# Cross-attention and feed-forward on one core: feed-forward matmuls in smaller pieces between the attention rounds

## The edit

In steps 1 to 7 the feed-forward stands in other places of TensorE's order. Pieces 3 to 7 of the first product no longer alternate with the row-score units but stand between the maxima's transposition and the third column-score round; the second product is issued in ranges of its 8 inner chunks, between column scores, values, transpositions and projections. Three row-score units of a block are issued in the step before (two before). The projection now precedes the query products. ScalarE's two feed-forward operations become two calls (`hidden`, `hidden_full`), placed among the exponentials; VectorE's order follows. The norm's correction becomes three fused operations instead of four, and the negated mean is no longer made. Keys and values are rebuilt once for each sequence, not for each block. The store and the load of blocks stand in another order.

```diff
@@ TensorE
-            def ffn_out(t, out=None, waits=None):
...
+            def ffn_out(i, t, ks, out=None):
...
+                for k in ks:
+                    if t == 0:
+                        if k == 0:
+                            eng.wait_ge(hf_done, 8 * i + 7)
+                        eng.wait_ge(h_lo, 8 * i + k + 1)
+                    for n, (a, b) in enumerate(PASSES):
+                        last = nc.tensor.matmul(out, hT[:, a, k, t * P:(t + 1) * P], w2[:, b, k, :],
...
+            def step(i, more):
+                f = i - 1
+                ffn_in(f, 0, f > 0)
+                unit(i, 3)
+                ffn_in(f, 1, f > 0)
+                unit(i, 4)
+                unit(i, 5)
+                ffn_in(f, 2)
+                unit(i, 6)
+                unit(i, 7)
+                ffn_in(f, 3)
+                transpose_maxima(i)
+                ffn_in(f, 4)
                 column_scores(i, 0)
-                if ffn:
-                    ffn_out(0, waits=8 * (i - 1))
+                ffn_in(f, 5)
+                ffn_in(f, 6)
                 column_scores(i, 1)
                 values(i, 0)
+                ffn_in(f, 7)
                 column_scores(i, 2)
+                ffn_out(f, 0, range(0, 4))
                 values(i, 1)
+                ffn_out(f, 0, range(4, 6))
                 column_scores(i, 3)
                 values(i, 2)
+                ffn_out(f, 0, range(6, 8))
+                ffn_out(f, 1, range(0, 2))
                 values(i, 3)
-                if more:
+                ffn_out(f, 1, range(2, 8))
+                if more:
+                    ffn_out(f, 2, range(0, 4))
                     transpose_rows(s_ps, xn, xn_done, xnT_ps, i + 1)
-                if ffn:
-                    ffn_out(1)
...
+                    ffn_out(f, 2, range(4, 8))
+                else:
+                    ffn_out(f, 2, range(0, 8))
+                project(i, 0)
+                project(i, 1)
+                ffn_out(f, 3, range(0, 2))
                 if more:
                     eng.wait_ge(xnT_lo, 2 * (i + 2))
                     query(0)
...
+                ffn_out(f, 3, range(2, 4))
+                if more:
                     query(1)
-                if ffn:
-                    ffn_out(2)
...
+                    unit(i + 1, 0)
                 transpose_rows(t_ps, xn2, xn2_done, x2nT_ps, i)
-                if more:
-                    scores_0(i + 1)
-                if ffn:
-                    ffn_out(3)
-                if more:
-                    scores_1(i + 1)
+                ffn_out(f, 3, range(4, 8))
+                if more:
+                    unit(i + 1, 1)
+                    unit(i + 1, 2)
@@ ScalarE
+            def step(i, more):
+                f = i - 1
+                for k in range(3):
+                    hidden(f, k)
+                    hidden_full(f, k)
+                hidden(f, 3)
+                maxima(i)
+                hidden_full(f, 3)
+                hidden(f, 4)
+                hidden_full(f, 4)
                 exponentials(i, 0)
                 if more:
                     inv_std(0, i + 1)
+                hidden(f, 5)
+                hidden_full(f, 5)
+                hidden(f, 6)
                 exponentials(i, 1)
+                hidden_full(f, 6)
+                hidden(f, 7)
+                even_numerators(i, 0)
+                exponentials(i, 2)
+                hidden_full(f, 7)
                 log_of(i, 0, 0)
-                even_numerators(0)
-                exponentials(i, 2)
                 log_of(i, 0, 1)
                 exponentials(i, 3)
...
@@ VectorE
             def normed(n, dst, src, done, i):
                 eng.wait_ge(rstd_done[n], i + 1)
-                nc.vector.tensor_tensor(y2[n][:, :], rstd[n][:, :], rstd[n][:, :], ALU.mult).then_inc(refined[n], 1)
...
+                nc.vector.scalar_tensor_tensor(vr[n][:, :], mv[n][:, :, 1], EPS, rstd[n][:, :],
                                                ALU.add, ALU.mult).then_inc(refined[n], 1)
...
+                nc.vector.scalar_tensor_tensor(corr[n][:, :], vr[n][:, :], -0.5, rstd[n][:, :],
+                                               ALU.mult, ALU.mult).then_inc(refined[n], 1)
...
+                nc.vector.scalar_tensor_tensor(istd[n][:, :], corr[n][:, :], 1.5, rstd[n][:, :],
+                                               ALU.add, ALU.mult).then_inc(refined[n], 1)
...
```

More of the change, by code:

```diff
@@ L32 @@
 HI, LO = 0, 1
-STAT_UNITS_0, STAT_UNITS = (7, 7, 7, 7), (1, 2, 4, 5)
 WARM_CTX, WARM_NORM, WARM_SCORES, WARM_ROWS, WARM_ROWS2 = 9, 6, 5, 2, 16
@@ L107, in xattn_ffn @@
         mv = [sb(f"mv{n}", [P, NT, 2]) for n in (1, 2)]
-        nmean = [sb(f"nmean{n}", [P, NT]) for n in (1, 2)]
         lnv = [sb(f"lnv{n}", [P, NT]) for n in (1, 2)]
         rstd = [sb(f"rstd{n}", [P, NT]) for n in (1, 2)]
-        y2 = [sb(f"y2_{n}", [P, NT]) for n in (1, 2)]
-        vy2 = [sb(f"vy2_{n}", [P, NT]) for n in (1, 2)]
+        vr = [sb(f"vr{n}", [P, NT]) for n in (1, 2)]
         corr = [sb(f"corr{n}", [P, NT]) for n in (1, 2)]
@@ L144, in xattn_ffn @@
         aggr_done = [sem(f"aggr{n}_done") for n in (1, 2)]
-        nmean_done = [sem(f"nmean{n}_done") for n in (1, 2)]
         lnv_done = [sem(f"lnv{n}_done") for n in (1, 2)]
@@ L206, in _ @@
             load_next(1)
[L207 to L210, removed]
+            for i in range(1, NBLK):
                 store(i - 1, 0)
-            store(NBLK - 3, 1)
-            store(NBLK - 2, 0)
-            store(NBLK - 2, 1)
+                if i + 1 < NBLK - 1:
+                    load_next(i + 1)
+                store(i - 1, 1)
             for t in range(NT):
@@ L262, in column_scores @@
                     eng.wait_ge(maxT_done, i + 1)
-                    eng.wait_ge(kp_ready, i + 1)
+                    eng.wait_ge(kp_ready, i // BLK_PER_B + 1)
                 else:
@@ L280, in values @@
                 if r == 0:
-                    eng.wait_ge(v_ready, i + 1)
+                    eng.wait_ge(v_ready, i // BLK_PER_B + 1)
                 if r == 2:
@@ L292, in values, with ffn_in @@
                 last.then_inc(pv_ps, 1)
-            def ffn_in(i, k, ffn_before=True):
-                if k < 2 and ffn_before:
+            def ffn_in(i, k, result_before=True):
+                if k < 2 and result_before:
                     eng.wait_ge(out_done, 2 * (i - 1) + k + 1)
@@ L306, in ffn_in @@
                     rows, range(KC)).then_inc(h_ps, 1)
-            def ffn_out(t, out=None, waits=None):
[L309 to L312, removed]
+            def ffn_out(i, t, ks, out=None):
                 if out is None:
                     out = g_ps[:, t // 2, (t % 2) * D:(t % 2 + 1) * D]
-                mm3(out, hidden_rows, lambda b, k: w2[:, b, k, :], range(FC)).then_inc(y_ps, 1)
@@ L318, in step @@
[L318 to L321, removed]
-                    if ffn:
[L323 to L328, removed]
+                for k in ks:
[5 more added lines that the diff above has]
+                        last = nc.tensor.matmul(out, hT[:, a, k, t * P:(t + 1) * P], w2[:, b, k, :],
+                                                start=(k == 0 and n == 0),
+                                                stop=(k == FC - 1 and n == len(PASSES) - 1))
@@ new lines, in ffn_out, with project @@
+                if k == FC - 1:
+                    last.then_inc(y_ps, 1)
+            def project(i, tp):
+                if tp == 0:
+                    eng.wait_ge(att_lo, 2 * (i + 1))
+                for t in (2 * tp, 2 * tp + 1):
+                    last = mm3(t_ps[:, tp, (t % 2) * D:(t % 2 + 1) * D],
+                               lambda a, c: attT[:, a, c, t * P:(t + 1) * P],
+                               lambda b, c: wo[:, b, c, :], range(KC))
+                last.then_inc(o_ps, 1)
@@ new lines, in unit, with step_0 @@
+            def unit(i, k):
+                if k == 0:
+                    eng.wait_ge(q_hi, HALVES * i + 1)
+                    eng.wait_ge(kd_ready, i // BLK_PER_B + 1)
+                if k == 1:
+                    eng.wait_ge(q_lo, HALVES * (i + 1))
+                if k >= 2:
+                    eng.wait_ge(max_done, 8 * i + k - 1)
+                row_scores(k)
+            def step_0():
+                for k in range(3, UNITS):
+                    unit(0, k)
+                transpose_maxima(0)
+                column_scores(0, 0)
+                column_scores(0, 1)
+                values(0, 0)
+                column_scores(0, 2)
+                values(0, 1)
+                column_scores(0, 3)
+                values(0, 2)
+                values(0, 3)
+                transpose_rows(s_ps, xn, xn_done, xnT_ps, 1)
+                keep_warm(WARM_ROWS)
+                eng.wait_ge(xnT_lo, 4)
+                query(0)
+                query(1)
+                eng.wait_ge(w_lo_pool, 1)
+                project(0, 0)
+                project(0, 1)
+                unit(1, 0)
```

(168 more changed lines are left out.)

## What the kernel has to compute

```python
x = x + _L0_xattn_ref(_layernorm(x, axis=-1), ctx_1024, ctx_1024, ...)
x = x + _L0_ffn_ref(_layernorm(x, axis=-1), L0_ffn_W1, L0_ffn_b1, L0_ffn_W2, L0_ffn_b2)

# _L0_xattn_ref
qh = (q @ Wq + bq).reshape(B, S, H, D_K).transpose(0, 2, 1, 3)
kh = k @ Wk + bk
vh = v @ Wv + bv
scores = jnp.einsum('bhqd,bkd->bhqk', qh, kh) / jnp.sqrt(jnp.float32(D_K))
p = jax.nn.softmax(scores, axis=-1)
out = jnp.einsum('bhqk,bkd->bhqd', p, vh)
out = out.transpose(0, 2, 1, 3).reshape(B, S, H * D_K)
return out @ Wo + bo

# _L0_ffn_ref
h = jax.nn.relu(jnp.einsum('bsh,hi->bsi', hidden_states, W1) + b1)
return jnp.einsum('bsi,ih->bsh', h, W2) + b2
```

## Where the time went without the edit

| | |
|---|---|
| time, median of 3 runs | 423.16 us (422.83 to 424.36) |
| time of the profiled execution | 424.81 us |
| its span | 423.1 us |
| TensorE matmul busy | 369.2 us (87%) |
| VectorE busy | 260.9 us (62%) |
| ScalarE busy | 235.6 us (56%) |
| GpSimd busy | 143.8 us (34%) |
| mean granted TensorE clock | 0.96 |

### Profiler output for the unedited kernel

One profiled execution on the slowest core, in us unless ns is written; L12 is line 12 of the kernel. 1 busy time (PEld: TensorE's weight loads), 2 busy tenths in 40 slices (PEclk: granted clock), 3 DMA queues, 4 the chain that ended last, 5 costly groups with the idle time before them and its releaser, 6 DMA issues.

```text
span 423.1 us, 6410 instructions
## 1 busy us (share of the span) xinstructions
PE 369.2 (87%) x2600; PEld 278.6 (66%) x2600; DVE 260.9 (62%) x531; ACT 235.6 (56%) x341; POOL 143.8 (34%) x139
## 2 busy tenths in 40 slices
PE   8769879868997899978997899989998799976897
PEld 7522768547882788547873688648774588636787
DVE  5765686468746786558746786558755685036451
ACT  3558317872487427782387526782377625781370
POOL 1592027612283026712274025712175024700110
PEclk9955699999999999999999999989999999998999
DMA  5900010001100010000200020000200000000001
GB/s 130 278 0 2 0 50 2 0 2 60 42 0 2 14 62 26 0 2 28 74 0 2 2 74 25 2 2 26 76 0 2 0 26 26 2 2 25 26 2 50
DMA packets 13316, 12.04 MB, mean 28 GB/s; under 512 B 2739, under 2 KB 13031, under 8 KB 13287
## 3 DMA queue, kind: packets, MB, share of 16 engines
q1 hardware_dynamic: 12743, 11.60, 8.8%
q10 hardware_dynamic: 544, 0.03, 0.1%
HBM read 7.44 MB, written 4.19 MB: 27 GB/s over the span
## 4 chain that ended last, share of the span: by engine, by line
PE 57%; ACT 20%; DVE 18%; issue 4%; DMA 1%; SPq 0%; DVEq 0%
PE g_ps L227 32%; ACT e_sb L467 11%; PE s_ps L227 7%; PE s_ps L269 6%; PE s_ps L247 4%; PE t_ps L235 3%; DVE st L558 3%; DVE x L661 2%; ACT logs L472 2%; DVE nmean L565 2%; ACT num_even L476 2%; PE s_ps L273 2%; ACT qT L449 1%; DVE attT L621 1%; DVE xnT L585 1%
## 5 line engine op out<-in xcount | busy, mean ns | idle before, releaser
L756 POOL TENSOR_TENSOR hT<-h_f,hT 128x512 fp32r<-128x512 f32 x56 | 72.8, 1299 | 84.4 <-ACT h_f L458 84.4
L227 PE MATMUL g_ps<-x2nT,w 128*128 128x512 f32 x384 | 100.1, 398 | 0.8 <-DVE x2nT L585 0.8
L227 PE MATMUL g_ps<-w,hT 128*128 128x256 f32 x672 | 85.7, 284 | 0.0
L227 PEld LDWEIGHTS g_ps<-w,hT 128*128 128x128 f32 x672 | 82.3, 190 | 4.2 <-POOL hT L756 2.9
L227 PEld LDWEIGHTS g_ps<-x2nT,w 128*128 128x128 f32 x384 | 68.7, 188 | 14.5 <-ACT h_f L458 1.7
L467 ACT ACTIVATE e_sb<-s_ps 77x2048 f32<-77x2048 f32 x32 | 60.0, 1874 | 22.7 <-PE s_ps L273 22.6
L454 ACT ACTIVATE hT<-g_ps,b_sb 128x512 fp32r<-128x512 f32 x64 | 44.0, 688 | 47.9 <-PE g_ps L227 46.8
L598 DVE TENSOR_REDUCE smax<-s_ps 128x8 f32<-128x616 f32 x64 | 50.5, 798 | 26.9 <-PE s_ps L247 26.9
L269 PE MATMUL s_ps<-qT,k_par 32*77 32x512 f32 x384 | 32.2, 439 | 16.7 <-ACT e_sb L467 15.7
L727 POOL TENSOR_TENSOR xb<-x_sb,bo_bc 128x1024 f32<-128x1024 f32 x8 | 19.2, 2395 | 76.6 <-DVE x L661 76.6
L289 PE MATMUL t_ps<-e_sb,v_cur 77*32 77x512 f32 x256 | 37.6, 662 | 7.0 <-ACT e_sb L467 6.9
(11 more groups left out here) (84 smaller groups left out, 470.0 us busy)
## 6 DMA issues: line engine op xcount, KB each, us to landing
x_sb<-in_x_dram SPq DMA_DIRECT2D x7, 512.0 KB, 3.5
out_dram<-x2b SPq DMA_DIRECT2D x14, 256.0 KB, 2.1
w_raw<-in_L_ffn_W_dram SPq DMA_DIRECT2D x2, 1024.0 KB, 8.4
x_sb<-in_x_dram SPq DMA_DIRECT2D x2, 256.0 KB, 3.2
out_dram<-x2b SPq DMA_DIRECT2D x4, 128.0 KB, 1.7
ctx_sb<-in_ctx_dram SPq DMA_DIRECT2D x1, 308.0 KB
wq_raw<-in_L_xattn_Wq_dram SPq DMA_DIRECT2D x1, 256.0 KB, 4.5
wo_raw<-in_L_xattn_Wo_dram SPq DMA_DIRECT2D x1, 256.0 KB, 5.0
```

The costliest lines, as they stand in the source:

```text
L227: last = nc.tensor.matmul(o, lhs(a, s), rhs(b, s), start=(j == 0), stop=(j == n - 1))
L756: nc.gpsimd.tensor_tensor(hT[:, LO, k, :], h_f[:, k % 2, :], f(hT[:, HI, k, :]), ALU.subtract).then_inc(h_lo, 1)
```

## On the chip

Run time went down by 5.6%.

The kernel after takes 400.07 us (median of 4 runs, 398.94 to 403.17), the kernel before 423.07 us beside it: a ratio of 0.9443, 95% interval 0.9404 to 0.9482, or 23.0 us less. The profiled execution took 403.17 us, with a span of 401.4 us.

What follows compares the result with a forecast made beforehand. TensorE was taken to bound the kernel, busy 42.56 of 48.16 us a step. Saving 4.5 us in each of 7 steps, 31 us, with nothing in head and tail, gave 423.2 - 31 = 392 us, range 386 to 404.

Steps and rivals of the forecast that it cites:

- the main mechanism: TensorE, steps 1 to 7: feed-forward pieces moved into its waits, 5.6 us a step, with no matmul removed.
- One norm operation fewer: VectorE's second norm: the saved operation shortens only the chain to that norm; no separate size given.
- 4.5 us saved in each of 7 steps: TensorE's idle 5.6 us a step shrinks to 1.1 us, saving 31 us in all.
- What was left, 1.1 us: TensorE, each step: small waits stay, with about 0.7 us at the end for normed transposition and first feed-forward piece.
- the head: The stretch before the seven steps: nothing saved there, nor in the tail.
- The strongest way to the other side: ScalarE's exponentials come late, each of four rounds holding TensorE over 1.5 us net: some 430 us; slower given 0.04.

## Review

### Why the prediction was right, and where it was off

The forecast was 392 us, 386 to 404; measured were 400.07 us. The direction, the main mechanism and its size per step held; two steps of the reasoning did not.

**The main cause is shown.** The kernel is faster because feed-forward matmuls stand where TensorE used to wait. A steady step fell from 48.1 to 43.8 us with TensorE as busy as before (42.6 us). With the new order alone, the old norm kept, the ratio to the time of before was 0.9475, against 0.9443 for the whole change. With 30 feed-forward matmuls taken out of the rounds again, and the order of the other engines kept, it was 1.0326: all of the gain gone. That this is even slower than the kernel before is due in part to a VectorE sum that takes 2.9 us in the new order and 0.69 in the old, and to a lower clock behind the longer wait. Not tried by themselves were the query products put behind the projection, with which a wait of 1.4 us for the normed rows went, and the keys made once a sequence; steps of the kernel after in which keys are rebuilt take as long as those in which they are not (43.77 and 43.79 us).

**One norm operation fewer**, the forecast said, shortens only the chain to the second norm. With the new norm alone, in the old order, the ratio was 0.985: a wait of 0.9 us a step for the second norm's rows went. What shortened the chain most was the negated mean that went with it, 1.27 us beside a GpSimd sum in the kernel before, not the operation saved (0.16 to 0.17 us). The new order removes the same wait with the old norm kept; there the GpSimd sum starts later, and the negated mean takes 0.17 us.

**The forecast had 4.5 us saved in each of 7 steps.** Measured were 4.3 us in a steady step, and 4.1 us in the last, where TensorE's waits fell from 7.4 to 3.3 us (2.0 + 1.0 + 3.2 + 1.2 before, 2.2 + 1.1 after). This term held. The forecast saw feed-forward pieces behind each column-score round and each value round; behind the second and fourth column-score rounds values follow directly, and no wait stands there.

**What was left, 1.1 us, has another cause than the forecast gave.** It was to be small waits for exponentials and about 0.7 us for transpositions and the first feed-forward piece at the step's end. There is a single wait of 1.15 us, at the fourth value round, which needs numerators that VectorE makes behind a sum of logarithms; that sum took 2.9 us instead of 0.69 because the new order lets it begin 0.03 us behind a GpSimd operation of 2.38 us. With that operation issued one place earlier the wait disappeared, a step took 42.6 us and the ratio to the time of before fell from 0.9443 to 0.9218. The forecast weighed each engine's own time, and two engines holding each other up was not in it. That the size fitted is luck.

**The forecast put the head at nothing, and that failed.** The head holds step 0, which has no feed-forward to put into waits, yet it got the new order of ScalarE and VectorE too. The wait for the normed rows grew from 1.58 to 3.88 us, a row-score unit put ahead of the first feed-forward piece waited 2.61 us for a maximum, and behind these waits matmuls ran at the lower clock (the query products took 5.49 us, and 3.06 us at the full one). Between the first column scores of steps 0 and 1 this cost 0.2 us and the 4.2 us of feed-forward (three pieces of 1.40 us) that left this stretch, 4.4 us in all. With step 0 alone put back towards the old order the ratio was 0.9267 instead of 0.9443, 7.4 us less. That is more than the 4.4 us lost: the query products, 4.92 us in the kernel before, now ran at the full clock too, and a wait of 1.48 us for the second norm's rows, which the kernel before still had in this step, was gone.

**The sum.** 31.5 us were forecast (4.5 x 7), 23.0 us came. 1.2 us are the 0.2 us less in six steps, 0.4 us the last step, 4.4 us step 0; together 6.0 of 8.5 us. The other 2.5 us were not pinned down. Executions differ by as much: the first column scores of step 0 began between 24.35 and 27.68 us in four profiles whose kernels are the same up to there, mainly by the first context load and the clock behind it.

**The strongest way to the other side**, late exponentials that hold TensorE in each round, did not come: no steady step of the kernel after has a wait for an exponential.

### What to carry to other kernels

When an engine that runs in written order sets the time and its idle time is a handful of waits, independent work put into each wait can win back most of them (here 4.3 of 5.6 us a step, and 5.5 once a VectorE sum was no longer held up), but only where it is put: with 3.5 us of the same matmuls a few places later all of the gain was gone. After such a move look at the first step, which has the new order without the work that fills it, and at pairs of VectorE and GpSimd operations with SBUF inputs that now fall together. Here these two places were worth 7.4 and 9.5 us by the ratios, each tried alone, beside the 23.0 us of the change.

### What was not expected of the hardware

A VectorE sum of two 128x512 tiles that takes 0.69 us took 2.9 us when it began 0.03 us behind a GpSimd sum of 2.38 us; the GpSimd operation kept its length (2.42 us where no such sum stood beside it). The kernel before shows the same in places: its negated mean of 128x4 elements takes 0.17 us at its shortest and 1.27 us in the median, and in the step read for the prediction it ends 0.02 us behind a GpSimd sum of 2.40 us.

One wait of 3.92 us in a step that was otherwise dense was followed by matmuls at a granted clock of 0.72 over 11 us, and TensorE's busy time in that step grew from 42.62 to 45.01 us. Waits of about 1 us, several in each step of the kernel before, left the granted clock at 1.00 in five of its six steady steps, the one read for the prediction among them; in the sixth, with no wait over 1.0 us, it was 0.96, and TensorE was busy 43.91 us. What set that one apart is open.
